# GNN and expert layer on one core: at most two row gathers in flight, and a plan of 16-bit words

**Profiler page.** How to read it: one execution, slowest core, us unless ns; L and a number is a source line. 1 busy time by engine, 2 the same in 40 slices (tenths; PEclk the granted TensorE clock), 3 DMA queues, 4 the chain that set the end, 5 groups by cost and what they waited for, 6 DMA issues and landing times. The chain is left out here.

```text
span 4090.0 us, 62819 instructions
## 1 busy us (share of the span) xinstructions
PE 2571.7 (63%) x15568; PEld 2023.9 (49%) x15569; DVE 1909.4 (47%) x4409; ACT 1507.4 (37%) x2731; POOL 2135.6 (52%) x2064
## 2 busy tenths in 40 slices
PE   2744444455555565565665666666666678999995
PEld 1633333344444444444444445445555567777774
DVE  4533333343444454444554556465656692333322
ACT  0641222222233332333333434344444445544443
POOL 0025555555555555455544545445554147777776
PEclk8976676676677677677777667677778789999998
DMA  3543443433434343333433334343444234454453
GB/s 103 157 128 113 120 120 114 125 117 109 124 117 129 114 123 115 107 116 120 120 112 111 121 120 123 115 124 117 122 122 121 65 54 76 80 80 79 79 81 53
DMA packets 231755, 444.52 MB, mean 109 GB/s; under 512 B 55833, under 2 KB 148797, under 8 KB 230784
## 3 DMA queue, kind: packets, MB, share of 16 engines
q0 software_dynamic: 114816, 262.31, 26.5%
q1 hardware_dynamic: 76924, 142.34, 11.1%
q10 hardware_dynamic: 39924, 38.86, 2.9%
HBM read 375.94 MB, written 68.81 MB: 109 GB/s over the span
## 5 line engine op out<-in xcount | busy, mean ns | idle before, releaser
L968 POOL DMA_INDIRECT m_rows<-table,src_col x1568 | 1547.0, 987 | 1612.3 <-SPq L956 908.5
L1331 PE MATMUL m_A<-m_msg,m_by_edge 128*128 128x260 f32 x3920 | 1332.0, 502 | 486.6 <-issue 282.6
L1331 PEld LDWEIGHTS m_A<-m_msg,m_by_edge 128*128 128x128 f32 x3920 | 971.4, 255 | 745.3 <-issue 522.7
L1317 PE MATMUL m_E<-m_look_parts,m_by_node 128*128 x7104 | 301.9, 167 | 641.3 <-issue 620.9
L1011 DVE TENSOR_TENSOR m_z<-m_E,m_rows 128x32 f32<-128x32 f32 x295 | 55.6, 188 | 1340.1 <-remote 1242.1
L1317 PEld LDWEIGHTS m_E<-m_look_parts,m_by_node 128*128 128x128 bf16 x7104 | 268.0, 99 | 759.3 <-issue 724.6
L1037 DVE TENSOR_TENSOR m_msg<-m_rows,m_A 128x2048 f32<-128x2048 f32 (+1 forms) x294 | 568.0, 1932 | 75.7 <-issue 63.4
L1197 ACT ACTIVATE m_z<-m_z 128x32 f32<-128x32 f32 x295 | 67.4, 228 | 1051.3 <-DVE m_z L1018 837.3
L1189 ACT ACTIVATE m_apart<-m_drow,nid 128x1024 bf16 x297 | 341.1, 1148 | 266.2 <-issue 172.9
L1001 DVE SCALAR_TENSOR_TENSOR m_by_edge<-dst_col,m_less_base,row 128x512 f32<-128x512 f32 x590 | 415.2, 744 | 0.5 <-issue 0.5
L1536 POOL DMA_INDIRECT out<-x_con,x_to_i x206 | 329.3, 1598 | 110.0 <-issue 77.8
(11 more groups left out here) (244 smaller groups left out, 2301.4 us busy)
## 6 DMA issues: line engine op xcount, KB each, us to landing
m_drow<-edges SPq DMA_DIRECT2D x196, 512.0 KB
m_rows<-table,src_col POOLq DMA_INDIRECT x1568
ydram<-m_y ACTq DMA_DIRECT2D x49, 264.0 KB
table<-f_rowbuf SPq DMA_DIRECT2D x14, 910.0 KB, 5.2
m_xb<-in_x ACTq DMA_DIRECT2D x48, 256.0 KB
out<-m_x ACTq DMA_DIRECT2D x48, 256.0 KB
f_xin<-in_x SPq DMA_DIRECT2D x13, 896.0 KB, 6.5
x_w<-in_L_ffn_expert_w SPq DMA_DIRECT2D x18, 256.0 KB, 5.8
```

Source lines behind the costliest of these rows:

```text
L968: nc.gpsimd.indirect_dma_start(rows[:, g % RING, j, :], None, table, bass.IndirectOffsetOnAxis(ap=K.src_col[:, g, j:j + 1], axis=0)).then_ ...
L1317: m = t.matmul(psE[i][:, 8 * j:8 * j + 8], by_node[i][:, j * P:(j + 1) * P], look_parts[:, bass.ds(b, 1), 8 * n:8 * n + 8].rearrange("p a ...
L1331: m = t.matmul(psA[i][:, 0:ROW], by_edge[i][:, j, :], msg[i][:, j, :], start=(j == tiles[0]), stop=(j == tiles[-1]))
```

**Old kernel.**

| what | value |
|---|---|
| time, median of 3 | 4103.83 us |
| span of the profiled execution | 4090.0 us |
| TensorE matmul busy | 2571.7 us (63%) |
| VectorE busy | 1909.4 us (47%) |
| ScalarE busy | 1507.4 us (37%) |
| GpSimd busy | 2135.6 us (52%) |
| indirect DMAs of L968 | 1568, 1547.0 us busy, 987 ns each |
| DMA, mean over the span | 109 GB/s |

**Reference program.**

```
h   = layernorm(x);  ft = (h @ W)                       # 4 heads of 64
e   = leaky_relu(e_src[src] + e_dst[dst], 0.2)          # per edge and head
a   = softmax of e over the edges with the same dst * dist
x1  = x + segment_sum(ft[src] * a, dst)                 # the part in question
y   = layernorm(x1);  rh = relu(y @ router_w1 + b1);  probs = softmax(rh @ router_w2 + b2)
out = x1 + sum over the 2 best experts of weight * mlp3(y)
```

**Modification.** Two things. Each ring slot gets two semaphores in place of one, one for even and one for odd tiles, and before each gather GpSimd waits until the gather two before it has landed; the wait at the head of each group for the slot's previous gathers is dropped. The plan has unsigned 16-bit words, in DRAM and in SBUF.

```
+FLIGHT = 2
-        tab_i = sb("tab_i", [1, PLAN], I32)
+        tab_i = sb("tab_i", [1, PLAN], U16)
...
-        plan = sb("plan", [1, PLAN], I32)
+        plan = sb("plan", [1, PLAN], U16)
...
-        gathered = [sem(f"gathered{i}") for i in range(RING)]
+        gathered = [[sem(f"gathered{f}_{i}") for i in range(RING)] for f in range(FLIGHT)]
...
             def announce(c, i):
-                sp.wait_ge(gathered[i], 16 * GT * (c + 1))
+                for f in range(FLIGHT):
+                    sp.wait_ge(gathered[f][i], 16 * (GT // FLIGHT) * (c + 1))
...
+            def landed(n):
+                pool.wait_ge(gathered[n % FLIGHT][n // GT % RING],
+                             16 * (n // GT // RING * (GT // FLIGHT) + n % GT // FLIGHT + 1))
+
             def gather(g):
                 for j in range(GT):
+                    if g or j >= FLIGHT:
+                        landed(g * GT + j - FLIGHT)
                     nc.gpsimd.indirect_dma_start(
                         rows[:, g % RING, j, :], None, table,
-                        bass.IndirectOffsetOnAxis(ap=K.src_col[:, g, j:j + 1], axis=0)).then_inc(gathered[g % RING], 16)
+                        bass.IndirectOffsetOnAxis(ap=K.src_col[:, g, j:j + 1], axis=0))\
+                      .then_inc(gathered[j % FLIGHT][g % RING], 16)
 
             for g in range(NG):
                 if g >= RING:
-                    pool.wait_ge(gathered[g % RING], 16 * GT * (g // RING))
                     pool.wait_ge(slot_free, g - RING + 1)
                 gather(g)
...
-    sched = nc.dram_tensor("sched", [1, PLAN], I32).ap()
+    sched = nc.dram_tensor("sched", [1, PLAN], U16).ap()
```

More of the change, by code:

```diff
@@ L8 @@
 I32 = mybir.dt.int32
+U16 = mybir.dt.uint16
 ALU = mybir.AluOpType
@@ L965, in _ @@
         def _(pool):
+            def landed(n):
+                pool.wait_ge(gathered[n % FLIGHT][n // GT % RING],
+                             16 * (n // GT // RING * (GT // FLIGHT) + n % GT // FLIGHT + 1))
             def gather(g):
                 for j in range(GT):
+                    if g or j >= FLIGHT:
+                        landed(g * GT + j - FLIGHT)
                     nc.gpsimd.indirect_dma_start(
                         rows[:, g % RING, j, :], None, table,
-                        bass.IndirectOffsetOnAxis(ap=K.src_col[:, g, j:j + 1], axis=0)).then_inc(gathered[g % RING], 16)
+                        bass.IndirectOffsetOnAxis(ap=K.src_col[:, g, j:j + 1], axis=0))\
+                      .then_inc(gathered[j % FLIGHT][g % RING], 16)
             for g in range(NG):
                 if g >= RING:
-                    pool.wait_ge(gathered[g % RING], 16 * GT * (g // RING))
                     pool.wait_ge(slot_free, g - RING + 1)
                 gather(g)
-            for i in range(RING):
-                pool.wait_ge(gathered[i], 16 * GT * NCH)
+            for f in range(FLIGHT):
+                for i in range(RING):
+                    pool.wait_ge(gathered[f][i], 16 * (GT // FLIGHT) * NCH)
         @block.vector
```

**Outcome.** Faster: a run takes 3.9% less time than it did.

The kernel after takes 3949.65 us (median of 4 runs) beside 4104.27 us for the kernel before; the ratio is 0.9614, with a 95% interval of 0.9592 to 0.9637. The profiled execution has a span of 3944.9 us in place of 4090.0 us. Nearly all of the gain lies in the main stage: from the start of the first gather to the end of the last one it took 2931 us before and 2797 us after.

A forecast was written before the change was run, and what follows sets the result against it. No main-stage engine was taken as full; TensorE was held by instructions late behind gather traffic. About 100 us seen gain from 4104 us, with slower gathers absorbed by GpSimd's slot wait, gave 4005 us, between 3830 and 4240.

The forecast's parts named there:

- Instructions reach TensorE late: Main stage: TensorE's 464 + 261 = 725 us on "issue" are late instructions; VectorE's 967 us wait is largely late lookups.
- Because gather traffic stands before them: Main stage: queued gather rows delay other engines' instructions; spacing gathers leaves fewer queued, most where the target broadcast runs beside them.
- the relief: TensorE in the main stage: 180 to 240 us of 725 us goes, half seen in the time, about 100 us.
- The price: GpSimd's gathers: 1.6 us each in place of 1.26, 12.8 us a group in place of 10.1, 470 us more per window.
- The landing delay: Gathers in the main stage: each lands about 2 us after its issue, used to estimate 1.6 us per gather.
- the slot wait: GpSimd in the main stage: its 820 us of waiting for slots can take the 470 us of slower gathers.
- The way to the other side: Gather phase: traffic itself starves TensorE, 1 us seen in each of 196 groups, 4300 us; chance of slower 0.38.

**Why the prediction had the side and the time right, and its mechanism wrong in one step.**

**The cause of the outcome.** The forecast was 4005 us, between 3830 and 4240. The kernel is faster, 3949.65 against 4104.27 us, because GpSimd no longer issues long series of indirect DMAs back to back. At 1.26 us from one to the next the other engines fell into stretches in which an instruction took 0.7 us and more to come: 110 stretches, 821 us, in the kernel before, and the more gathers had followed each other so, the likelier: 9% of the gathers that began a series of such short distances lay in a stretch, 71% of the eighth ones. With the wait for the gather two before, which held GpSimd 728 us in 2000 us, there are none; 28% of the gathers still come within 1.35 us of the last, but never more than two in one series. With the same waits set four gathers back, where they held it 7.8 us, 763 us of such stretches were there and the ratio to the kernel before was 0.986 in place of 0.961.

**"Instructions reach TensorE late" was right for the lookups, and for the sums only in part.** The forecast read TensorE's idle time of 725 us under "issue" as late instructions, and VectorE's 967 us of waiting as largely the late lookups. From 700 to 2700 us the lookups' issue time fell from 407.0 to 2.2 us, but that of the sum matmuls only from 210.7 to 149.3 us: most of the latter lay outside the starved stretches and was no part of what the change could free.

**"Because gather traffic stands before them" was wrong, and this is the step that failed.** With the gathers cut to 4 floats a row the DMA traffic fell from 120 to 49 GB/s, and the kernel took 4096.59 us, a ratio of 0.9975, with 810 us of starved stretches. And with the memset described below the traffic was 140 GB/s against 118 in the kernel before, without one stretch. Leaving out the 512 KB broadcasts of the target numbers, which the forecast named as the place where the relief would be largest, gave 0.9957 against 0.9951 for the 16-bit plan alone. What helps is that the issues do not run back to back: with a memset of GpSimd before each gather, and a wait on it, the gathers came 1.56 us apart, no stretch was left and the kernel took 3671.09 us, a ratio of 0.902. Up to three gathers were then in flight, 1.16 earlier ones on average when one began, more than the 1.02 of the kernel without broadcasts, which had 841 us of stretches; so the depth of the queue is not the cause either.

The rows that the forecast used could have warned: the traffic in the window before the stretch's end was 104 GB/s at a DMA share of 0.34. DMA engines that are busy a third of the time are a weak reason for waits of 1.5 us. That the stretch ended with the traffic was no proof for the traffic, since gathers were issued until just before it, and rows moved only with gathers; the two were never apart in that trace.

**The sum: two terms were off and met in the middle.** The relief was put at a quarter to a third of TensorE's 725 us, half of it seen, about 100 us. In truth three quarters of such idle time went (407.0 + 210.7 = 617.7 us in 2000 us, then 2.2 + 149.3 = 151.5), and with it all starved stretches, 821 us in which the engines worked slowly; 155 us were seen in the time, some 20 of them by the 16-bit plan. The price was put at 1.6 us for a gather, 12.8 us for a group, to be taken by GpSimd's waiting for slots. Measured over the whole main stage a gather took 2797 / 1568 = 1.78 us, 14.3 us for a group (2931 / 1568 = 1.87 us before, waits for slots included). The landing delay was guessed at 2 us and is 1.50 us in the median, but 2.6 us or more for one gather in ten, and with a wait on it every slow landing holds the next issue. So the slot wait was used up, GpSimd's chain of landings became the bound (SyncE waited 1825.5 us of 2000 for rows), and most of what the engines got back went into waiting for it. That was the term that was missing: what a cap costs once the starvation is gone. The kernel with the memset shows its size: the same relief with gathers at 1.56 us has a ratio of 0.902 in place of 0.961, which is 0.059 of 4104 us or some 240 us less than the kernel after (an estimate, as each ratio is to its own runs of the kernel before). That 4005 us came out near the measured 3949.65 us is luck: relief and price were both put too low.

**The 16-bit plan**, put at nothing, has a ratio of 0.9951 (0.9925 to 0.9976): small but not nothing. Its starved time is not less (855 us), and nothing in its trace says where the half per cent comes from.

**The way to the other side** was that traffic itself starves TensorE, so that a longer gather phase starves it longer (4300 us). It did not come: with the traffic cut from 120 to 49 GB/s the starvation stayed, and with longer gather phases and 125 GB/s, as in the kernel after, there was none.

Behind the two semaphores for each slot stands a rule of the Trainium skill, "DMA: Bandwidth & Descriptors", section "Why a DMA increments its semaphore by 16 and not by 1": two transfers in flight on one semaphore can fill a count before the first has landed whole, so each needs its own. The trace shows the 16 completion writes of each gather; no run here counted single gathers on one semaphore. The same page, section "SWDGE vs HWDGE vs iDMA", says that software on GpSimd computes the descriptors of its DMAs and writes them to rings in SBUF. The cut of the rows to 4 floats, which left a gather at 0.95 us and the starvation as it was, agrees with a cost in that work and not in the bytes. Whether it blocks a path that the engines share, and which, no run here shows.

**What stays open.** With the memset there but no wait behind it, the gathers came 1.45 us apart and 425 us of starved stretches were left (3769.62 us, ratio 0.919). Whether a series of gathers becomes harmless by its distance, somewhere between 1.45 and 1.56 us here, or by GpSimd standing still before a gather, wasn't tried further. Nor do the runs show whether the late instructions are late in being fetched or in being let through, or whether GpSimd's own work holds them up or the handling of each gather's transfers, which lasts beyond it.

**What to carry to other kernels.**

When several engines stand under "issue" in the same microseconds, and many of their register operations take the same long time, look for an engine that issues indirect DMAs without a pause, and put some tenths of a microsecond between them. Pace the issue rather than wait for landings: a cap on what is in flight ties each issue to the slowest landing, and here it reached two fifths of what pacing gained (0.961 against 0.902). Before naming traffic as the cause, read the DMA share in the stretch, and cut the bytes while the instructions stay.

**What the runs showed of the hardware.**

- With GpSimd's indirect DMAs 1.26 us apart (0.95 us each), the other engines had stretches of 7 us in the median, over 14 us for one in ten, with one instruction per 0.7 to 1.4 us on TensorE and 0.70 us for about a quarter of the register operations on VectorE, ScalarE and SyncE. At 1.45 us the time in such stretches halved (425 us), at 1.56 us with a hold before each gather there were none.
- This did not depend on the bytes: 2 KB or 133 KB for a gather, 810 and 855 us of starved stretches. Nor on the rate: at 140 GB/s, with a pause before each gather, there was no stretch, at 118 GB/s without it 110.
- It builds up over several gathers: with each gather within 1.4 us of the last, 9% of the first gathers of a series lay in a stretch, 38% of the sixth, 91% of the tenth; with series of at most two there was none.
- A gather of 128 rows of 1040 bytes took 0.95 us to issue; its first packet started 1.65 us after the start of the issue, and it had landed 1.50 us (median) after the issue ended.
